# Two prior chunks of a state-space scan: from state-by-state reductions to token-on-partition steps through TensorE strips

### What is the reference?

```python
# x: (2, 2048, 128) float32; h = layernorm(x) * (1 + ca) + sa
xz = h @ W_in.T;  xi, z = split(xz)
u  = silu(causal_conv4(xi) + conv_b)            # (b, s, 256)
B, C = split(u @ W_x.T)                         # 16 states each
dt = softplus(u @ W_dt.T + b_dt)                # (b, s, 256)
dA  = exp(dt[..., None] * A)                    # A = -exp(A_log), (256, 16)
dBu = dt[..., None] * B[:, :, None, :] * u[..., None]
s_t = dA_t * s_(t-1) + dBu_t;  y_t = sum_n s_t * C_t   # scan over tokens
y = (y + D * u) * silu(z);  x = x + ga * (y @ W_out.T)
x = x + gb * ffn(layernorm(x) * (1 + cb) + sb)  # binarised weights, gelu
```

### Which lines change?

The states left by chunks 1 and 2 are no longer made tile by tile. Their tokens go on the partitions instead: TensorE multiplies 32 channels of the suffix sums of dt (`dt_pair`, as stationary operand) by a block-diagonal matrix of A (`diag_a`, 32 x 512), which gives for 128 tokens the exponents of 16 states x 32 channels; ScalarE takes the exponential of two such strips, VectorE multiplies them by the transposed dt x u (broadcast over the states), and TensorE contracts over the tokens with B, in four column strips, into one bank. Sixteen groups of two steps do it; the sums are copied, transposed and added to the older state. B of chunks 1 and 2 is no longer stored to DRAM and spread. The own chunk's projections move ahead of the steps, GpSimd makes all 32 own drives into buffers of their own (`own_d`) meanwhile, and then takes 30 of the 32 products with C, while VectorE keeps the scans and products 29 and 31. A scan now writes SBUF instead of PSUM, except for those two tiles. The work for the gates and the folded weights moves from stage 1 to the own stage.

```diff
...
-PHASES = ((0, 1), (1, 2), (OWN, 1))
-OWN_PHASE = len(PHASES) - 1
...
-DT_AT = ((), (19, 21), (22, 25), (17, 19))
-DTU_AT = ((), (20, 21), (23, 25), (18, 20))
...
+STRIP = 32
+STRIPS = P // STRIP
+SPREAD = NSTATE // STRIPS
+SEQ_OF = (0, 2, 1, 3)
+GROUPS = [(half, c, blk) for half in range(HALF) for c in (2, 1) for blk in range(TT)]
+STEPS = HALF * len(GROUPS)
+HALF_GROUPS = len(GROUPS) // HALF
+HALF_STEPS = STEPS // HALF
+LOADS = HALF * 2
+LOAD_STEPS = STEPS // LOADS
+EARLY = 4
+E_RING = 3
+S_RING = 14
+DVE_PRODUCTS = (29, 31)
...
-        brep = sb("brep", [P, NSTATE, 2, CH])
-        drive = sb("drive", [P, RING, WIDE * CH])
+        dt_own = log_t[OWN % 2]
+        dtu_sb = sb("dtu", [P, NCH - 1, HALF, CH])
+        dtu = [dtu_sb[:, c % OWN, :, :] for c in range(NCH)]
+        bc_rows = sb("bc_rows", [2 * NSTATE, NCH - 1, CH])
+        bc_sb = [bc_rows[:, (0, 0, 1, 2)[c], :] for c in range(NCH)]
+        b_t = sb("b_t", [P, 2, TT, 2 * NSTATE])
+        brep = sb("brep", [P, NSTATE, CH])
+        own_d = sb("own_d", [P, TILES, CH])
+        drive = own_d[:, 0:RING, :]
...
-        b_own, c_own = b_place(OWN), 1 - b_place(OWN)
...
+        xn_rows = xn[:].rearrange("p c t d -> p c (t d)")
+        h_rows = h_all[:, 0:2 * CH].rearrange("p (a t) -> p a t", a=2)
+        e_places = (xn_rows[:, 0:2, :], xn_rows[:, 2:4, :], h_rows)
+        x_places = (front_a[:], front_b[:])
+        s_places = [v[:, k, :] for v, n in ((xn_rows, 4), (h_rows, 2), (front_a, 4), (front_b, 4)) for k in range(n)]
...
+        step_banks = (da_ps[:, 0:2, :], da_ps[:, 2:4, :], ab_ps[:])
...
+        def step_slot(q):
+            return q % 2 if q < EARLY else (q - EARLY) % 3
...
-            store_bc(1)
-            for k in range(BLOCKS):
-                if k not in PE_BLOCKS:
-                    spread(1, k, 0, b_place(1), b_full)
-                if k == 2:
-                    store_bc(2, False)
-            sp.wait_ge(bc_stored[2], 16)
-            for k in range(BLOCKS):
-                wait_b_used(k, 0)
-                if k not in PE_BLOCKS:
-                    spread(2, k, 0, b_place(2), b_full)
+                spread(0, (j + HEAD_SPREAD // PER_BLOCK) % BLOCKS, 0, brep, b_full)
             store_bc(OWN)
             for k in range(BLOCKS):
-                wait_b_used(k, 1)
-                spread(OWN, k, 0, b_own, b_full)
-                spread(OWN, k, 1, c_own, c_full)
+                spread(OWN, k, 0, own_d[:, NSTATE:, :], own_b_full)
+            sp.wait_ge(S["drive_pool"], TILES - HEAD_SPREAD)
+            for k in range(BLOCKS):
+                spread(OWN, k, 1, brep, c_full)
...
-            for ph in range(len(PHASES)):
-                for i in range(TILES):
-                    if not dve_drives(ph, i):
-                        drive_tile(pool, ph, i, S["drive_pool"])
+            pool.wait_ge(S["a_ready"], 1)
+            pool.wait_ge(S["rows_r"], STRIPS + 1)
+            pool.tensor_tensor(diag_a[:], a_c.unsqueeze(2).to_broadcast([P, TILES, STRIP]),
+                               ident_rows[:].unsqueeze(1).to_broadcast([P, TILES, STRIP]), ALU.mult
+                               ).then_inc(S["diag_a_r"], 1)
+            for i in range(HEAD_SPREAD, TILES):
+                half, n = divmod(i, NSTATE)
+                pool.wait_ge(S["dtu_done"], half + 1)
+                if i >= RING:
+                    pool.wait_ge(S["part_done"], i - RING + 1)
+                pool.wait_ge(b_full[n // PER_BLOCK], 16)
+                pool.tensor_tensor(drive[:, i % RING, :], dtu[0][:, half, :], brep[:, n, :], ALU.mult
+                                   ).then_inc(S["drive_pool"], 1)
+            pool.wait_ge(S["part_done"], TILES)
+            for i in range(TILES):
+                half, n = divmod(i, NSTATE)
+                if n == 0:
+                    pool.wait_ge(S["dtu_done"], made(OWN, half))
+                pool.wait_ge(own_b_full[n // PER_BLOCK], 16)
+                pool.tensor_tensor(own_d[:, i, :], dtu[OWN][:, half, :], own_d[:, NSTATE + n, :], ALU.mult
+                                   ).then_inc(S["own_drive"], 1)
+            for i in range(TILES):
+                if i in DVE_PRODUCTS:
+                    continue
+                n = i % NSTATE
+                if i < NSTATE:
+                    pool.wait_ge(c_full[n // PER_BLOCK], 16)
+                pool.wait_ge(S["scan_done"], i + 1)
+                place = s_places[i % S_RING]
+                pool.tensor_tensor(place, place, brep[:, n, :], ALU.mult).then_inc(S["c_pool"], 1)
...
+            def step(q):
+                act.wait_ge(S["step_mm"], q + 1)
+                if q >= E_RING:
+                    act.wait_ge(S["x_done"], q - E_RING + 1)
+                act.activation(e_places[q % E_RING], step_banks[step_slot(q)], ACT.Exp).then_inc(S["e_done"], 1)
+            def own_decay(i):
+                half = i // NSTATE
+                before = i - DA_BANKS
+                if before < 0:
+                    act.wait_ge(S["e_done"], max(q for q in range(STEPS) if step_slot(q) == i // 2) + 1)
+                else:
+                    act.wait_ge(S["scan_done"], before + 1)
+                if before in DVE_PRODUCTS:
+                    act.wait_ge(S["c_dve"], DVE_PRODUCTS.index(before) + 1)
+                act.activation(own_decay_place(i), dt_own[:, half, :], ACT.Exp, scale=a_c[:, i:i + 1]
+                               ).then_inc(S["own_da"], 1)
+            def copy_sums(half):
+                act.wait_ge(S["o_sums"], HALF_GROUPS * (half + 1))
+                act.activation(o_sb, bank_c, ACT.Copy).then_inc(S["o_copied"], 1)
...
+            def beside_steps(q):
+                if q == 0:
+                    prior_span()
+                if q == 2:
+                    bc_copy(OWN)
+                    copy_b()
+                    for half in range(HALF):
+                        soft_exp(OWN, half)
+                        soft_log(OWN, half, 1)
+                if q in (3, 4):
+                    keep_own_dt(q - 3)
+                if q == HALF_STEPS + 4:
+                    copy_sums(0)
...
+            def step(q):
+                half, c, blk, pr = step_parts(q)
+                dve.wait_ge(S["d_load"], q // LOAD_STEPS + 1)
+                dve.wait_ge(S["e_done"], q + 1)
+                g = q // HALF
+                if g >= 2:
+                    dve.wait_ge(S["o_sums"], g - 1)
+                pair = slice(blk * P + pr * 2 * STRIP, blk * P + (pr + 1) * 2 * STRIP)
+                d = bank_y[:, pair].rearrange("p (j d) -> p j d", j=2)
+                dve.tensor_tensor(x_places[g % 2][:, 2 * pr:2 * pr + 2, :].rearrange("p j (n d) -> p j n d", n=NSTATE),
+                                  e_places[q % E_RING].rearrange("p j (n d) -> p j n d", n=NSTATE),
+                                  d.unsqueeze(2).to_broadcast([P, 2, NSTATE, STRIP]), ALU.mult).then_inc(S["x_done"], 1)
+            def carry_states(half):
+                states = slice(half * NSTATE, (half + 1) * NSTATE)
+                if half == 0:
+                    dve.wait_ge(S["old_done"], 1)
+                dve.wait_ge(S["o_turned"], half + 1)
+                turned = bass.AP(stage_ps, CH, [[2 * CH, P], [STRIP + SPREAD, STRIPS], [P + 1, SPREAD]])
+                dve.tensor_tensor(carry[:, states].rearrange("p (s i) -> p s i", s=STRIPS), turned,
+                                  old[:, states].rearrange("p (s i) -> p s i", s=STRIPS), ALU.add
+                                  ).then_inc(S["carry_done"], 1)
             def scan(i):
-                q = OWN_PHASE * TILES + i
-                dve.wait_ge(S["da_ready"], q + 1)
-                wait_drive_made(dve, q)
+                half = i // NSTATE
+                dve.wait_ge(S["own_da"], i + 1)
+                dve.wait_ge(S["own_drive"], i + 1)
+                dve.wait_ge(S["carry_done"], half + 1)
+                da = own_decay_place(i)
+                to = da if i in DVE_PRODUCTS else s_places[i % S_RING]
                 if i == 0:
-                    dve.wait_ge(S["scan_done"], OWN_PHASE * TILES)
-                da = decay_place(OWN_PHASE, i)[:, 0, :]
-                dve.tensor_tensor_scan(da, da, drive[:, q % RING, 0:CH], carry[:, i:i + 1], ALU.mult, ALU.add
+                    dve.wait_ge(S["x_done"], STEPS)
+                if i >= S_RING:
+                    dve.wait_ge(S["sum_done"], i - S_RING + 1)
+                elif i >= 6:
+                    dve.wait_ge(S["o_sums"], len(GROUPS) - (i < 10))
+                dve.tensor_tensor_scan(to, da, own_d[:, i, :], carry[:, i:i + 1], ALU.mult, ALU.add
                                        ).then_inc(S["scan_done"], 1)
             def c_product(i):
-                n = i % NSTATE
-                if i < NSTATE and n % PER_BLOCK == 0:
-                    dve.wait_ge(c_full[n // PER_BLOCK], 16)
-                dve.wait_ge(S["scan_done"], OWN_PHASE * TILES + i + 1)
-                q = OWN_PHASE * TILES + i
```

(205 more changed lines are left out.)

434 lines of the change are left out of this document (173 added, 261 removed).

### Where does the old version spend its time?

The page is one execution under the profiler, slowest core; times in us unless marked ns, Lnnn a source line. Parts: engine busy times, 40 slices in busy tenths (PEclk is TensorE's granted clock), DMA queues, the critical chain, the costliest instruction groups (busy, mean ns, idle before and its releaser), DMA issues.

```text
span 223.0 us, 1702 instructions; the slowest of 8 cores (217.7 to 223.0 us)
## 1 busy us (share of the span) xinstructions
PE 151.5 (68%) x380; PEld 61.5 (28%) x380; DVE 171.1 (77%) x319; ACT 119.6 (54%) x166; POOL 138.9 (62%) x107
## 2 busy tenths in 40 slices
PE   8699996999708618985392030548666675888895
PEld 2243342323203203421130030512111121422584
DVE  2579939658897589719861879999999999999520
ACT  2417485999835227889406788753333443442280
POOL 1008169999990659998542999994777776650000
PEclk9969799999965555999655555576999999999999
DMA  4960399204489940000699625050000000000001
GB/s 84 306 185 2 80 287 285 111 18 188 91 153 222 328 159 0 0 0 12 161 340 323 221 85 173 22 185 0 0 0 0 0 0 0 1 0 1 0 3 49
DMA packets 15007, 22.72 MB, mean 102 GB/s; under 512 B 1426, under 2 KB 5140, under 8 KB 14996
## 3 DMA queue, kind: packets, MB, share of 16 engines
q1 hardware_dynamic: 14996, 22.61, 34.5%
HBM read 22.08 MB, written 0.52 MB: 101 GB/s over the span
## 4 chain that ended last, share of the span: by engine, by line
PE 28%; DVE 26%; issue 21%; POOL 10%; DMA 6%; ACT 5%; SPq 1%; DVEq 0%; POOLq 0%; ACTq 0%
DVE da_ps L705 16%; POOL drive L293 10%; PE stage_ps L942 5%; PE stage_ps L910 3%; DMA brep<-bc_scratch 3%; DMA bdt_row<-in_bdt 3%; DVE da_ps L687 3%; PE stage_ps L952 3%; PE a L952 3%; ACT da_ps L474 2%; PE a L910 2%; DVE drive L289 2%; DVE drive L714 2%; PE stage_ps L922 1%; PE da_ps L1116 1%
## 5 line engine op out<-in xcount | busy, mean ns | idle before, releaser
L293 POOL TENSOR_TENSOR drive<-dtu,brep 128x512 f32<-128x512 f32 (+1 forms) x86 | 132.8, 1577 | 43.7 <-PE stage_ps L977 15.0
L687 DVE CUSTOM_DVE_ANT_0 da_ps<-da_ps,drive,old 128x1024 f32<-128x1024 f32 x32 | 40.5, 1288 | 13.0 <-ACT da_ps L474 13.0
L977 PE MATMUL stage_ps<-drive,ident 128*128 128x512 f32 x64 | 36.7, 667 | 19.1 <-DVE drive L714 19.1
L474 ACT ACTIVATE da_ps<-dt_pair,cols 128x1024 f32<-128x1024 f32 x32 | 35.3, 1114 | 15.8 <-DVE carry L687 11.2
L705 DVE TENSOR_TENSOR_SCAN da_ps<-da_ps,carry,drive 128x512 f32<-128x512 f32 x32 | 40.9, 1281 | 0.1
L474 ACT ACTIVATE da_ps<-log_t,cols 128x512 f32<-128x512 f32 x32 | 22.0, 693 | 33.5 <-DVE drive L714 31.8
L687 DVE CUSTOM_DVE_ANT_0 da_ps<-da_ps,drive 128x512 f32<-128x512 f32 x32 | 21.6, 708 | 9.3 <-POOL drive L293 6.0
L474 ACT ACTIVATE da_ps<-dt_first,cols 128x512 f32<-128x512 f32 x32 | 20.6, 678 | 12.0 <-DVE part L687 8.3
L942 PE MATMUL stage_ps<-bc_sb,pick 32*128 32x512 f32 x16 | 13.2, 970 | 16.2 <-DVE drive L289 8.2
L977 PEld LDWEIGHTS stage_ps<-drive,ident 128*128 128x128 f32 x64 | 10.0, 195 | 44.7 <-DVE drive L714 44.5
L714 DVE TENSOR_TENSOR drive<-da_ps,brep 128x512 f32<-128x512 f32 x32 | 21.6, 676 | 0.0
(11 more groups left out here) (188 smaller groups left out, 212.9 us busy)
## 6 DMA issues: line engine op xcount, KB each, us to landing
brep<-bc_scratch SPq DMA_DIRECT2D x36, 512.0 KB, 9.7
x_in<-in_x SPq DMA_DIRECT2D x4, 256.0 KB, 6.5
convw<-in_convw_t SPq DMA_DIRECT2D x1, 512.0 KB, 6.4
w<-in_w_t SPq DMA_DIRECT2D x2, 256.0 KB
win<-in_win_t SPq DMA_DIRECT2D x1, 256.0 KB, 5.4
wdt<-in_wdt_t SPq DMA_DIRECT2D x1, 256.0 KB, 5.4
wmod_sb<-in_wmod SPq DMA_DIRECT2D x1, 256.0 KB, 6.2
bc_scratch<-bc_sb SPq DMA_DIRECT2D x4, 64.0 KB, 1.7
```

Source lines behind the costliest of these rows:

```text
L293: eng.tensor_tensor(whole, dtu[:, first:first + n_chunks, half, :], brep[:, n, place:place + n_chunks, :], ALU.mult).then_inc(done, 1)
L474: act.activation(decay_place(ph, i).rearrange("p c t -> p (c t)"), decay_time(ph, half), ACT.Exp, scale=a_c[:, column(ph, i):column(ph, i) ...
L687: dve.tensor_tensor_reduce(da, da, drive[:, q % RING, 0:PHASES[ph][1] * CH], 1.0, initial, ALU.mult, ALU.add, result[:, col:col + 1]).then ...
L977: pe.matmul(y_banks[half], ident[:], drive[:, q % RING, 0:CH], start=False, stop=(n == NSTATE - 1)).then_inc(S["sum_done"], 1)
```

### How long did it take before?

| | us |
|---|---|
| time, median of 3 runs | 226.89 (226.81 to 227.6) |
| span of the profiled execution (slowest core, 7) | 223.0 |
| its own wide reductions (chunks 1 and 2) begin | 80.13 |
| first own scan begins | 148.48 |
| last own product done, TensorE takes over the end of the chain | 206.32 |
| VectorE busy / GpSimd / ScalarE / TensorE | 171.1 / 138.9 / 119.6 / 151.5 |

### Did it help?

New time over old: 0.866, so faster.

The changed kernel takes 196.9 us where the one before took 226.9: 0.866 times the time (95% interval 0.862 to 0.870).

A forecast was written before the change was run, and what follows sets the result against it. Wide decays and drives held up the prior-chunk stage, VectorE bound the own stage; TensorE was to pace the new steps. Near 10 us from the steps and 11 from the own stage, 21 to 22 off 226.9, gave 205 us, range 194 to 220.

The forecast's parts named there:

- The two mechanisms that carry the gain: Strip-packed steps replace the nearer prior chunks' wide stage, near 10 us; products moved to GpSimd shrink own stage by 11 us.
- its strips in two pairs one after the other: In the steps, each group's four row strips on TensorE run as two pairs, estimated at 3.0 us a group.
- two warm-up rows of 1.14 and 1.07 us: TensorE profile rows before the change: four row or column strips took 1.14 and 1.07 us, so strips run beside each other.
- 3.0 us a group and 61 us for the steps: Prior-chunk steps: 48 us for 16 groups, some 12 us for own projections and bubbles, running from about 77 to 138 us.
- 47 us for the own stage: Own stage on VectorE: 32 scans at about 1.35 us, two products, 4 us of gate work, some 47 us.
- The tail: The end of the kernel after the own stage: claimed unchanged.
- The way to the other side: TensorE's clock stays at half level through the steps: 6 us a group, end near 180, about 245 us; slower 0.10.

### Why was the prediction right, and where its sizes were off?

The forecast was 205 us (194 to 220), a gain of 21 to 22 us; the measured gain is 30 us, with the time at 196.9. The two mechanisms that carry the gain were right. Both gains were sized too small, and the picture inside the steps, with TensorE as the only limit and its strips in two pairs one after the other, was not what the trace shows.

**The main cause, in two halves.** The kernel lost two limits, each worth about 14 us on the slowest core. First, the states of the two nearer prior chunks no longer hang on wide drives. In the kernel before, GpSimd and VectorE in the stage of those chunks (80 to 148.5 us):

```profile
L293 POOL TENSOR_TENSOR drive<-dtu,brep 128x1024 f32<-128x1024 f32 (+1 forms) x26 | 55.9, 2197 | 13.9 <-DVE carry L687 13.9
L687 DVE CUSTOM_DVE_ANT_0 da_ps<-da_ps,drive,old 128x1024 f32<-128x1024 f32 x32 | 40.5, 1288 | 13.0 <-ACT da_ps L474 13.0
```

GpSimd worked for 55.9 of 68 us there, VectorE's reductions for only 40.5; GpSimd's 13.9 us of waiting ended on VectorE's reductions, VectorE's 13.0 on the exponentials. Another 9 us of the chain that ended last (109.56 to 118.76 us) was TensorE spreading B and making the own chunk's projections. The steps put that part of the arithmetic into TensorE's strips; they end with the first own scan at 134.99 us in place of 148.48. With both other parts of the change undone (products with C on VectorE, own drives late), the kernel takes 212.9 us, so this half alone is worth about 14. It is the steps and all that moved with them, the own projections and the work on the gates too; no run parts these, and which wait of the old stage cost what was not tested. Second, VectorE lost 30 of 32 products in the own stage, 59.0 to 44.6 us. With the products put back alone it took 212.5 us, with that stage at 62.0 us.

**The parts depend on each other.** The forecast had GpSimd make the own drives during the steps, from 91 to 132 us, and its products be hidden behind the scans; the drives ran from 92.47 us to 132. Shown: with only the drives made late the kernel took 228.5 us and the stage 77.9, the 62 operations of 1.26 us one after the other; with the products on VectorE, early or late drives made no difference (212.5 and 212.9 us). The time in which GpSimd would have idled is what pays for the second half, and the steps are what set it free.

**Row and column strips run side by side.** The forecast took this from two warm-up rows of 1.14 and 1.07 us for four strips; after the change four took 1.31 and 1.07 us in the steps. With all of them on one row strip the same matmuls made the steps 139 to 149 us long and the kernel 295.9 us, by the loss of concurrency and by the granted clock, which fell to its half level. This is the condition on which the whole form rests. The Trainium skill, page "TensorE: Matmul & The Clock Gate", section "Why this matters for your kernels", says that matmuls over 32 rows on different row groups run at once and that the gain is the concurrency, a single such matmul taking the same time as one over 128 rows. The traces agree: four took 1.31 us side by side, and 0.89 us each at a granted clock of 1.00 where they shared a strip, with 0.96 us for each matmul over 128 rows near them.

**Step mis-sized: 3.0 us a group and 61 us for the steps.** A group is two steps, 128 tokens of a prior chunk. The forecast took TensorE as the limit, with the two pairs of strips of a group one after the other, and let the steps run from 77 to 138 us. They ran from 83.27 to 134.99, 52 us. They began 6 us later, behind the own chunk's convolution and gates on TensorE (68.7 to 79.8 us) and ScalarE; but both pairs of a group mostly ran together, so that TensorE needs 1.3 + 1.1 = 2.4 us a group, and VectorE's two products of 1.22 us set about the same pace. The late start and the short length partly cancel, so it is in part luck that the end at 134.99 lies near the forecast 138. With VectorE's product halved the steps fell by only 2.8 us (50.1 to 47.3); with the sums on TensorE shortened they did not fall, at a lower granted clock (0.87). So the three engines are near each other (TensorE 43.9, VectorE 39.8 and ScalarE 36.4 us busy of 50.1 on one core), and none of them can be called the limit alone.

**Step mis-sized: 47 us for the own stage.** The forecast counted it to VectorE's last product with C, 57.8 us before; counted so it took 42.5 us (134.99 to 177.53). Scans without a product between them start 1.2 us apart (four in 4.81 us), where 1.35 had been allowed, and the operation itself is nearly unchanged, at 1.26 us after 1.28. The forecast's own terms, 32 x 1.35 + 2 x 0.68 + 4, come to 48.6 and not 47, which would have made the forecast about 207 us.

**Two us are in the base.** The forecast drew its sum on the slowest core of a profiled execution with a span of 223.0 us, and took it off the median of 226.9. On the slowest cores the span fell by 27.9 us, the time by 30. In the executions whose span and time both were recorded they lie 1.7 to 1.9 us apart, so the execution before that was profiled was a quick one, near 225 us. Averaged over the eight cores the own stage begins 15.5 us earlier and is 14.4 us shorter, 29.9 us together, which is what the time fell by.

**The tail** was forecast unchanged, and is: 15.5 us from the last gating product to the end in both.

**The way to the other side** was the clock: at its half level through the steps, with 6 us a group and 245 us. It did not come (0.93 to 1.00 in the steps, a mean over each core's stage). For a moment early in the steps the clock did stand at 0.50, and one group, from one set of column strips to the next, then took 98.89 - 95.00 = 3.9 us and not 6:

```profile
95.00 1.94 PE L1042 MATMUL stage_ps<-front_a,b_t 128*32 128x512 f32 x8
...
98.89 1.86 PE L1042 MATMUL stage_ps<-front_b,b_t 128*32 128x512 f32 x8
```

A group took 2.7 us on average (twelve in 32.1 us), so sixteen at 3.9 would have added some 20 us, an estimate from these rows; the forecast's own 6 us would by its terms add 48 us and end the steps near 186, not 180. A clock at half level through this stage is possible: with all strips on the same 32 rows it stood at 0.50 for some 130 us while TensorE was busy for 145 of 147 us. What holds it up when the strips lie beside each other no run shows.

### What carries over to other kernels?

Before moving work to an idle engine, ask what it does in that stage and whether that can be done a stage earlier: here 38 us of products fitted on GpSimd only because 40 us of drives had left, and with the drives made late the same move gave back all of the 30 us. When small contractions are packed into an array in strips, check in the trace that strips on different rows start together; the value is in that, not in the smaller matmul. Once a stage has three engines within a fifth of each other, taking work from one of them buys little: 15 us less on VectorE gave 2.8.

### What did the runs show of the hardware that was not expected?

A TensorE without a gap can stay at its half clock. With the step matmuls all on the same 32 rows it was busy for 145.2 of 147.0 us on the slowest core at a mean clock of 0.53, at 0.5 in every slice from the 15th to the 32nd; with the same number of matmuls spread over four row strips it was busy for 42.8 to 45.3 of 49.3 to 51.7 us and the clock was 0.93 to 1.00. With fewer columns in the sums it was 0.86 to 0.90. The Trainium skill, page "TensorE: Matmul & The Clock Gate", section "What's actually happening", has the gate set by how busy the array has been recently. By the busy time of these runs that is not enough: the stage with the larger busy share had the lower clock. What it follows instead is not settled by these runs.

Scans are no slower for writing SBUF in place of PSUM (1.26 against 1.28 us), and GpSimd's products ran at 1.26 us beside VectorE's scans.
